# Triangle output: when the last pair of rows goes through norm, feed-forward and projections

## The chip, the cores and the metric

One Trainium2 chip, all eight of its cores. Each core runs the same program on its own copy of an image (four cores share one image, each rolled so that its own rows come first), without talking to the others. The metric is the device time in microseconds of the slowest core, the median of the runs shown.

## The reference

Four layers on x of 2 x 64 x 64 x 256 floats. Only the first matters here, and the first lines of the second:

```python
scores = einsum('bijhd,bjlhd->bijlh', q, k) / sqrt(dk)
att = softmax(scores, axis=2)
out = einsum('bijlh,bijhd,bjlhd->bilhd', att, v1, v2)
attn_out = out.reshape(B, N, N, D) @ Wo
h = layer_norm(x + attn_out, g_agg, be_agg)
h = layer_norm(relu(h @ W1 + b1) @ W2 + b2 + h, g_out, be_out)
# next layer: f, g, h are projections of this result, attention over all 4096 pixels
f, g, h = xf @ kernel_f, xf @ kernel_g, xf @ kernel_h
```

For each image row i (64 of them) and pixel l, attention gives 256 numbers; a row pair is then 128 pixels, one per partition, and goes through output projection, first norm, feed-forward, second norm and the three projections of the next layer.

## The kernel before, in words

The stage is the function `triangle_output` (lines 368 to 856). It works in 16 steps of four image rows, that is two pairs (m = 2s and 2s + 1, 32 pairs in all), and each step in 16 turns (`TURNS`). In a turn one product W of V2 and v1 is made, ten of sixteen by VectorE (line 827) and six by GpSimd (line 851), and TensorE multiplies it with the attention weights (line 573). `MINE` = 256 turns have such products.

Beside them, each pair goes through a chain of stages. Each stage has a number (lines 395 to 398), and `pair_at(turn, after)` (line 453) tells for which pair m the stage numbered `after` is due in a turn: pair m's stage stands in turn after + 17 + 8m. So the two pairs of a step are eight turns apart, and the last pairs, 30 and 31, run wholly or mostly after turn 256, where no products are left.

The stages of one pair, with engine and line:

- ATTN 0: output projection of the attention, TensorE, four matmuls (line 596), into the left half of the PSUM bank OUT. It waits for the first operation of STATS1 of the pair before and of STATS2 of the pair before (lines 593, 594).
- STATS1 1: VectorE adds x (line 796) and takes statistics (788, 790). ROOT1 2: ScalarE, square root (670). FACTORS1 3: VectorE (808, 810). NORM1 4: ScalarE writes hn (710).
- TURN1 5: TensorE transposes hn through the bank OVER (536). GAIN1 6: ScalarE applies gain and shift and writes hT (675); it waits until DOWN of the pair before has read hT (line 720).
- UPWARD 7: TensorE, 16 matmuls into the bank UP (606); it waits for COPY of the pair before (603). RELU 8: ScalarE (732). DOWN 10: TensorE, eight matmuls (615) and four that add hT (617), into the right half of OUT; it waits for STATS1 of the pair behind (613).
- STATS2 11, ROOT2 12, FACTORS2 13, NORM2 14: as before, with b2 added (802) and xn written (716), two slots.
- TURN2 15 (536), GAIN2 16 (675, writes x1T), PROJECT 17: TensorE, four matmuls with all three kernels (625) into UP. It waits for RELU of the pair behind (line 623).
- COPY 18: ScalarE copies the keys (739) and values (741) out of UP. TURN_FG 19 and COPY_FG 20, for odd pairs only: the keys of two pairs are transposed together (536) and copied (748).
- SyncE stores xn and the values one turn behind COPY (508, 510), and the transposed keys one turn behind COPY_FG (516). At the end it waits for all stores (523 to 525); then the next stage begins, whose first instruction on SyncE loads keys from what was stored (line 1000).

Every engine executes its program in order, and the order is written out by this turn loop: for each turn, the stages that are due, in the order of the engine's tuple. On TensorE (line 645) that is ATTN, TURN1, UPWARD, DOWN, TURN2, PROJECT, TURN_FG. On ScalarE (750, 751) GAIN1 and GAIN2 come first, then ROOT1, NORM1, RELU, ROOT2, NORM2, COPY, COPY_FG. On VectorE (831) STATS1, FACTORS1, STATS2, FACTORS2. Counting from turn 257, pair 30 has its stages at their own number, pair 29 at number - 8, and pair 31 at number + 8.

```python
m, rest = divmod(turn - after - TURNS - 1, TURNS // 2)
return m if rest == 0 and 0 <= m < PAIRS else None
```

The order on TensorE from turn 257 on is therefore, before the change (pair in brackets): ATTN (30), PROJECT (28), DOWN (29), TURN1 (30), UPWARD (30), TURN2 (29), ATTN (31), PROJECT (29), DOWN (30), TURN_FG (29), TURN1 (31), UPWARD (31), TURN2 (30), PROJECT (30), DOWN (31), TURN2 (31), PROJECT (31), TURN_FG (31).

Of the kernel before, what the change touches and what calls it, by code (L numbers as in the profile page):

```python
# [367 lines left out]
def triangle_output(nc, chip, x, kept, wo, w1, b1, w2, b2, g_agg, be_agg, g_out, be_out, w_fg, w_h,  # L368
# [12 lines left out]
    STEPS, PAIRS = N // QUAD, N // PAIR  # L381
    LC = 8
    NCH = N // LC
    TURNS = 2 * NCH
# [14 lines left out]

    NEXT = (2, 4)  # L400
    VALUES = 2
    with ExitStack() as ctx:
        def sb(name, shape, dt=F32):
            return ctx.enter_context(nc.sbuf_tensor(name, shape, dt))
# [36 lines left out]
        stats2, root2, factors2, norm2, xn_transposed, x1T_copied, fgh_done, fgh_copied = chip.sems(  # L441
            "stats2 root2 factors2 norm2 xn_transposed x1T_copied fgh_done fgh_copied")
# [10 lines left out]
        def pair_at(turn, after):  # L453

            m, rest = divmod(turn - after - TURNS - 1, TURNS // 2)
            return m if rest == 0 and 0 <= m < PAIRS else None

        def next_at(turn, after):

            for a in range(2):  # L460
                step, rest = divmod(turn - after - NEXT[a], TURNS)
                if rest == 0 and 0 <= step < STEPS - 1:
                    return 2 * (step + 1) + a
            return None
# [4 lines left out]
        with nc.Block() as block:  # L469
            @block.sync  # L470
            def _(sp):
# [28 lines left out]
                for turn in ALL:  # L500
                    m = pair_at(turn, STATS1 + 1)
                    if m is not None and m + XS < PAIRS:
                        sp.wait_ge(stats1, 2 * m + 1)
                        load_x(m + XS)
                    m = pair_at(turn, COPY + 1)
                    if m is not None:
                        sp.wait_ge(norm2, m + 1)
                        sp.dma_start(xn_dram[PAIR * m:PAIR * (m + 1)].rearrange("i l c -> (i l) c"), xn[:, m % 2, :]).then_inc(xn_stored[m % 2], 16)
                        sp.wait_ge(fgh_copied, 2 * m + 2)
                        sp.dma_start(h_dram[PAIR * m:PAIR * (m + 1)].rearrange("i l c -> (i l) c"), h_out[:, m % 2, :]).then_inc(fgh_stored[m % 2], 16)  # L510
                    m = pair_at(turn, COPY_FG + 1)
                    if m is not None and m % 2 == 1:
                        sp.wait_ge(fg_copied, m // 2 + 1)
                        for a in range(2):
                            at = slice(PAIR * (m - 1 + a), PAIR * (m + a))
                            sp.dma_start(fg_dram[:, at, :].rearrange("d i l -> d (i l)"), fg_out[a * FG:(a + 1) * FG, :]).then_inc(fg_stored, 16)
                    if turn % TURNS == 0 and 0 < turn // TURNS < STEPS - 1:
                        s = turn // TURNS + 1
                        sp.wait_ge(pv_done, (s - 1) * TURNS)
                        load_att(s)  # L520
                        load_inverse(s)
# [6 lines left out]
            def _(pe):  # L528
# [10 lines left out]
                def turn_x(m):  # L539
                    wait(pe, x_loaded[m % XS], 16 * (m // XS))  # L540
                    turn_over(x_in[:, m % XS], transposed, xT_copied, m)

                def first_values(m):
                    s, a = m // 2, m % 2
                    pe.wait_ge(xT_copied, m + 1)
                    wait(pe, w_done, (s - 1) * ND)
                    wait(pe, v1_copied, m)
                    for k in range(KC):
                        m_ = nc.tensor.matmul(psum[:, V1[s % 2], a * C:(a + 1) * C], xT[:, k, :], wv_sb[:, k, :],
                                              start=(k == 0), stop=(k == KC - 1))  # L550
                    m_.then_inc(v1_done, 1)
# [69 lines left out]
                def project(m):  # L621
                    pe.wait_ge(x1T_copied, m + 1)
                    pe.wait_ge(relu_done, min(m + 2, PAIRS))
                    for k in range(KC):
                        m_ = nc.tensor.matmul(psum[:, UP, 0:FG + C], x1T[:, k, :], wfgh_sb[:, k, :],
                                              start=(k == 0), stop=(k == KC - 1))
                    m_.then_inc(fgh_done, 1)
# [15 lines left out]
                picked = psum[:, PICKED, 0:KC * QUAD * LC].rearrange("p (t i g q) -> p t i g q", t=KC, i=QUAD, g=2)  # L643
                own_head = ident[:].rearrange("p (q i h) -> p h i q", q=4, i=QUAD)
                later = ((ATTN, attention_out), (TURN1, turn_hn), (UPWARD, upward), (DOWN, down), (TURN2, turn_xn), (PROJECT, project), (TURN_FG, turn_fg))
                turn_x(0)
                first_values(0)
                turn_x(1)
                first_values(1)
                for turn in ALL:  # L650
# [7 lines left out]
                    if (m := next_at(turn, 0)) is not None:  # L658
                        turn_x(m)
                    if (m := next_at(turn, VALUES)) is not None:  # L660
                        first_values(m)
# [5 lines left out]
            def _(act):  # L667
# [11 lines left out]
                def keep(n):  # L679

                    s, c = divmod(n, NCH)
                    act.wait_ge(o_picked, n + 1)
                    if c == 0:
                        wait(act, attn_done, 2 * (s - 1))
                    nc.scalar.activation(OT[:, s % 2, :, :, c * LC:(c + 1) * LC],  # L685
                                         psum[:, PICKED, 0:KC * QUAD * LC].rearrange("p (t i l) -> p t i l", t=KC, i=QUAD),
                                         ACT.Copy).then_inc(o_kept, 1)
# [6 lines left out]
                def v1_copy(m):  # L694

                    s, a = m // 2, m % 2
                    act.wait_ge(v1_done, m + 1)
                    wait(act, w_pool_done, (s - 1) * NP_)
                    nc.scalar.activation(v1[:, s % 2, a, :], psum[:, V1[s % 2], a * C:(a + 1) * C], ACT.Copy).then_inc(v1_copied, 1)  # L699
# [56 lines left out]
                for turn in ALL:  # L756
# [18 lines left out]
                    if turn % 2 == 0 and 0 < turn <= MINE:  # L775
                        keep(n - 1)
                    if (m := next_at(turn, VALUES + 1)) is not None:
                        v1_copy(m)
# [1792 lines left out]
def conv_sequence(nc, x, wq, wk, wv1, wv2, wo, w1, b1, w2, b2, g_agg, be_agg, g_out, be_out,  # L2571
# [29 lines left out]
    with ExitStack() as ctx:  # L2601
        chip = Chip(nc, ctx)
        with ExitStack() as triangle:
            kept = TriangleOperands(nc, triangle)
            with nc.cleanup_on_exit():
                prepare(nc, chip, corners, x3, x3_early)
                triangle_scores(nc, chip, x, wq, wk, wv1, wv2, kept, e_dram, inverse_dram)
            with nc.cleanup_on_exit():
                triangle_output(nc, chip, x, kept, wo, w1, b1, w2, b2, g_agg, be_agg, g_out, be_out, (kernel_f, kernel_g),
                                kernel_h, e_dram, inverse_dram, x1, fg, h)  # L2610
# [88 lines left out]
```

## Time and profile before

| what | value |
|---|---|
| median of 3 runs | 1761.64 us (1760.35 to 1762.5) |
| profiled execution, its own time | 1759.27 us |
| its span, slowest core (core 3) | 1757.4 us |
| spans of the eight cores | 1732.9 to 1757.4 us |
| this stage's products end, next stage starts (core 3) | about 732 us, 778.83 us |

The profile is of one execution. The span runs from the first to the last instruction of a core; the profiled execution's own time is 1.87 us longer, and the median of the runs is 2.37 us above that. TensorE's clock has two levels, 1.2 and 2.4 GHz, and a granted clock of 0.50 in a row is the lower one all the time, 1.00 the higher. In the timeline, a row gives the start, the time to the end of the last of its instructions, and in brackets the idle time before it and what ended it. Ends of matmuls are modelled.

### The profile page before, as it was taken

To read this page: it belongs to the slowest core of one execution; us is meant where nothing else is said; L and a number is where in the kernel's file an instruction comes from. 1 tells how busy PE (TensorE), PEld (TensorE's weight loads), DVE (VectorE), ACT (ScalarE), POOL (GpSimd) and SP (SyncE) were. 2 spreads that over 40 slices of the span, in tenths; PEclk is the share of its full clock that TensorE was granted. 3 is DMA by queue.
4 is the path that set the end of the run, shared out by engine and by line. 5 is a ranking of instruction groups with operands and counts; after the bars stand their busy time and mean duration, and the time that the engine had idled before them with its cause. 6 is when DMAs were issued, how large, how long until landed. Compare 5 with 4: busy or idle time off the path is not lost. (4 is left out here: it accounts for less than half of the span.)

```text
span 1757.4 us, 42423 instructions; the slowest of 8 cores (1732.9 to 1757.4 us)
## 1 busy us (share of the span) xinstructions
PE 1584.2 (90%) x17368; PEld 1389.4 (79%) x17368; DVE 1211.0 (69%) x1812; ACT 920.8 (52%) x2139; POOL 717.8 (41%) x315
## 2 busy tenths in 40 slices
PE   6997699999999999847999999999998999985677
PEld 5884488888888888735999999999987799873555
DVE  2337798888889898517876776787646686635565
ACT  3665245555555555435556556556656555552434
POOL 1002799889889988514211101101102211015541
PEclk9998899999999999966999999999999899996779
DMA  3336411111111111023700010000002302127982
GB/s 79 67 67 183 108 42 35 43 48 43 34 43 48 43 40 33 25 68 99 260 26 27 1 27 26 26 2 27 31 4 64 110 1 82 31 66 231 328 280 97
DMA packets 96705, 127.15 MB, mean 72 GB/s; under 512 B 19205, under 2 KB 78489, under 8 KB 96505
## 3 DMA queue, kind: packets, MB, share of 16 engines
q1 hardware_dynamic: 84617, 81.23, 16.6%
q0 software_dynamic: 11888, 43.13, 7.4%
q8 instruction: 141, 2.31, 0.5%
q14 instruction: 59, 0.48, 0.1%
HBM read 81.85 MB, written 42.47 MB: 71 GB/s over the span
## 5 line engine op out<-in xcount | busy, mean ns | idle before, releaser
L851 POOL TENSOR_TENSOR W_pool<-V,v 128x2048 f32<-128x2048 f32 x96 | 495.3, 5258 | 75.7 <-PE psum L573 46.6
L827 DVE TENSOR_TENSOR W<-V,psum 128x2048 f32<-128x2048 f32 x160 | 399.9, 2551 | 6.4 <-ACT v L699 6.4
L1109 PE MATMUL psum<-attention_V_hi,attention_e_hi 128*128 128x258 f32 x1024 | 293.6, 287 | 5.1 <-DVE layer_y L1246 4.0
L1113 PE MATMUL psum<-attention_V_hi,attention_e_lo 128*128 128x258 f32 x1024 | 289.9, 283 | 0.0
L1111 PE MATMUL psum<-attention_V_lo,attention_e_hi 128*128 128x256 f32 x1024 | 288.1, 281 | 0.0
L1289 DVE TENSOR_TENSOR attention_e_lo<-attention_e,attention_e_hi 128x512 fp32r<-128x512 f32 x256 | 184.7, 725 | 109.4 <-ACT attention_e_hi L1179 108.3
L1178 ACT ACTIVATE attention_e<-psum 128x512 f32<-128x512 f32 x256 | 153.2, 598 | 189.0 <-PE psum L1062 188.7
L1109 PEld LDWEIGHTS psum<-attention_V_hi,attention_e_hi 128*128 128x128 f32 x1024 | 194.3, 190 | 17.0 <-issue 6.5
L1111 PEld LDWEIGHTS psum<-attention_V_lo,attention_e_hi 128*128 128x128 f32 x1024 | 194.9, 190 | 9.8
L1113 PEld LDWEIGHTS psum<-attention_V_hi,attention_e_lo 128*128 128x128 f32 x1024 | 194.2, 190 | 0.0
L573 PE MATMUL psum<-W,att 128*32 128x256 f32 x2560 | 180.0, 401 | 5.4 <-DVE W L827 5.2
L1199 DVE TENSOR_REDUCE attention_tops<-psum 128x1 f32<-128x512 f32 x256 | 163.7, 686 | 26.5 <-PE psum L1044 26.1
L1335 POOL TENSOR_TENSOR attention_x_in<-attention_x_in,attention_gain_row 128x256 f32<-128x256 f32 x32 | 33.0, 1030 | 364.6 <-DVE attention_e_lo L1289 364.6
L1179 ACT ACTIVATE attention_e_hi<-psum 128x512 fp32r<-128x512 f32 x256 | 152.1, 594 | 0.0
L573 PEld LDWEIGHTS psum<-W,att 128*32 128x32 f32 x2560 | 129.1, 183 | 24.8 <-issue 14.0
L2509 DVE SCALAR_TENSOR_TENSOR dcn_blend<-dcn_pix,weight,dcn_blend 128x256 f32<-128x256 f32 x216 | 91.0, 480 | 48.2 <-ACT dcn_blend L2522 36.4
L772 ACT ACTIVATE o<-psum,inverse_sums 128x256 f32<-128x256 f32 x256 | 118.1, 539 | 6.8 <-PE psum L573 6.7
L2564 PE MATMUL psum<-dcn_w,dcn_bT 128*128 128x256 f32 x288 | 88.3, 436 | 36.3 <-issue 27.1
L685 ACT ACTIVATE OT<-psum 128x64 f32<-128x64 f32 x128 | 28.8, 225 | 164.1 <-PE psum L586 162.8
L573 PE MATMUL psum<-W_pool,att 128*32 128x256 f32 x1536 | 108.9, 390 | 3.9 <-POOL W_pool L851 3.5
L1062 PE MATMUL psum<-attention_Q,attention_K 98*128 98x512 f32 x256 | 102.8, 402 | 1.8 <-ACT attention_e_hi L1179 1.3
L1044 PE MATMUL psum<-attention_K,attention_Q 96*128 96x512 f32 x256 | 87.5, 430 | 18.5 <-DVE attention_Q L1189 13.9
(251 smaller groups left out, 3234.9 us busy)
## 6 DMA issues: line engine op xcount, KB each, us to landing
corners_dram<-attention_zeros SPq DMA_DIRECT2D x20, 512.0 KB, 16.1
e_dram<-S SPq DMA_DIRECT2D x16, 512.0 KB
att<-e_dram SPq DMA_DIRECT2D x64, 128.0 KB, 2.9
x_dram<-layer_y SPq DMA_DIRECT2D x10, 512.0 KB, 6.0
x_in<-in_x_dram SPq DMA_DIRECT2D x32, 128.0 KB, 2.2
x_in<-in_x_dram SPq DMA_DIRECT2D x64, 64.0 KB, 3.1
x_row<-in_x_dram SPq DMA_DIRECT2D x32, 128.0 KB, 2.2
x_dram<-xn SPq DMA_DIRECT2D x32, 128.0 KB, 2.2
```

The costliest lines, as they stand in the source:

```text
L573: m_ = nc.tensor.matmul(psum[32 * q:32 * q + QUAD * HEADS, SUMS[c % 2], g * C:(g + 1) * C], heads[:, :, c * LC + l], slot[:, l, :], start= ...
L772: m_ = nc.scalar.activation(o[:, n % 2, g * C:(g + 1) * C], psum[:, SUMS[n % 2], g * C:(g + 1) * C], ACT.Copy, scale=inverse[:, s, c, g:g ...
L827: nc.vector.tensor_tensor(W[:, w % WS], V2[:, c * LC:(c + 1) * LC, :], psum[:, V1[s % 2], None, a * C:(a + 1) * C].broadcast_to([P, LC, C] ...
L851: nc.gpsimd.tensor_tensor(W_pool[:, w % WP], V2[:, c * LC:(c + 1) * LC, :], v1[:, s % 2, a, None, :].broadcast_to([P, LC, C]), ALU.mult).t ...
L1062: nc.tensor.matmul(psum[:, 4 + k % 2, at], K[:, k * P:(k + 1) * P], Q[:, t % 2, at], start=True, stop=True).then_inc(scored, 1)
L1109: nc.tensor.matmul(psum[:, j, 0:C + 2], e_hi[:, k % RING, part], V_hi[:, k, :], start=first, stop=False)
L1111: nc.tensor.matmul(psum[:, j, 0:C], e_hi[:, k % RING, part], V_lo[:, k, :], start=False, stop=False)
L1113: m = nc.tensor.matmul(psum[:, j, 0:C + 2], e_lo[:, k % RING, part], V_hi[:, k, :], start=False, stop=final)
L1178: nc.scalar.activation(e[:, k % RING, at], psum[:, 4 + k % 2, at], ACT.Exp, scale=scale)
L1179: nc.scalar.activation(e_hi[:, k % RING, at], psum[:, 4 + k % 2, at], ACT.Exp, scale=scale).then_inc(raised, 1)
L1199: nc.vector.tensor_reduce(tops[:, j, c:c + 1], psum[:, bank, :], AX.X, ALU.max).then_inc(unit_free, 1)
L1289: nc.vector.tensor_tensor(e_lo[:, k % RING, at], e[:, k % RING, at], e_hi[:, k % RING, at].bitcast(F32), ALU.subtract).then_inc(split, 1)
```

## The change

Pair 31, and that pair alone, is due four turns behind pair 30 and not eight. Its projection gets one wait more, for the copies of pair 30 out of UP.

```diff
     NEXT = (2, 4)
     VALUES = 2
+    CLOSER = 4
...
         def pair_at(turn, after):
 
             m, rest = divmod(turn - after - TURNS - 1, TURNS // 2)
-            return m if rest == 0 and 0 <= m < PAIRS else None
+            if rest == TURNS // 2 - CLOSER and m == PAIRS - 2:
+                return PAIRS - 1
+            return m if rest == 0 and 0 <= m < PAIRS - 1 else None
...
                 def project(m):
                     pe.wait_ge(x1T_copied, m + 1)
                     pe.wait_ge(relu_done, min(m + 2, PAIRS))
+                    if m == PAIRS - 1:
+                        pe.wait_ge(fgh_copied, 2 * m)
```

Pair 31 then has its stages at number + 4, counting from turn 257. The order on TensorE becomes: ATTN (30), PROJECT (28), DOWN (29), ATTN (31), TURN1 (30), UPWARD (30), TURN2 (29), TURN1 (31), PROJECT (29), DOWN (30), UPWARD (31), TURN_FG (29), DOWN (31), TURN2 (30), PROJECT (30), TURN2 (31), PROJECT (31), TURN_FG (31). On ScalarE, from turn 261: NORM1 (30), ROOT2 (29), GAIN1 (30), ROOT1 (31), NORM2 (29), GAIN2 (29), NORM1 (31), RELU (30), GAIN1 (31), COPY (29), RELU (31), ROOT2 (30), COPY_FG (29), NORM2 (30), GAIN2 (30), ROOT2 (31), NORM2 (31), COPY (30), GAIN2 (31), COPY (31), COPY_FG (31). On VectorE: STATS1 (31), FACTORS2 (29), FACTORS1 (31), STATS2 (30), FACTORS2 (30), STATS2 (31), FACTORS2 (31).

## Rows read from the trace of the kernel before

**Rows 1.** Page, part 1: busy us (share of the span) and instructions of each engine.

```profile
PE 1584.2 (90%) x17368; PEld 1389.4 (79%) x17368; DVE 1211.0 (69%) x1812; ACT 920.8 (52%) x2139; POOL 717.8 (41%) x315
```

**Rows 2.** Cores: us from first to last instruction, mean granted TensorE clock.

```profile
core 1: 1755.0 us, clock 0.947
core 2: 1743.3 us, clock 0.950
core 3: 1757.4 us, clock 0.946
```

**Rows 3.** Stretches of core 3: us, busy us (instructions) by engine, clock, DMA.

```profile
742.00:756.00 14.00, 9.07 (x45) 6.99 (x42) 4.23 (x15) 5.89 (x19) 0.00 (x0) 0.88 0.07 22
752.00:756.00 4.00, 1.43 (x10) 0.93 (x8) 1.41 (x5) 1.28 (x5) 0.00 (x0) 0.99 0.13 41
756.00:760.00 4.00, 3.84 (x18) 3.60 (x18) 0.00 (x0) 0.56 (x2) 0.00 (x0) 0.58 0.13 41
```

**Rows 4.** Timeline of core 2: start us, us, engine, line, operation.

```profile
736.44 1.03 PE L596 MATMUL psum<-wo_sb,OT 128*128 128x256 f32 x4
...
737.51 0.42 DVE L796 TENSOR_TENSOR res<-psum,x_row 128x256 f32<-128x256 f32 x1 [5.69 <-PE psum L596]
...
742.15 0.42 DVE L802 TENSOR_TENSOR res<-psum,b_row 128x256 f32<-128x256 f32 x1 [2.72 <-PE psum L617]
...
743.52 0.79 ACT L675 ACTIVATE hT<-psum,shift,gain 128x128 f32<-128x128 f32 x2
...
744.36 2.05 PE L606 MATMUL psum<-hT,w_sb 128*128 128x128 f32 x16 [2.04 <-ACT hT L675]
...
746.25 0.38 PE L536 MATMUL psum<-ident,xn 128*128 128x128 f32 x2
...
746.67 0.81 ACT L675 ACTIVATE x1T<-psum,shift,gain 128x128 f32<-128x128 f32 x2 [1.87 <-PE psum L536]
747.37 1.14 ACT L732 ACTIVATE uT<-psum,b_sb 128x128 f32<-128x128 f32 x4
...
748.65 1.31 PE L625 MATMUL psum<-wfgh_sb,x1T 128*128 128x320 f32 x4 [1.16 <-ACT uT L732]
...
749.80 1.89 PE L615 MATMUL psum<-w_sb,uT 128*128 128x256 f32 x8
...
752.18 0.42 DVE L802 TENSOR_TENSOR res<-psum,b_row 128x256 f32<-128x256 f32 x1 [2.73 <-PE psum L617]
...
755.26 2.05 PE L606 MATMUL psum<-hT,w_sb 128*128 128x128 f32 x16 [0.90 <-ACT hT L675]
...
759.55 1.81 PE L625 MATMUL psum<-wfgh_sb,x1T 128*128 128x320 f32 x4 [2.02 <-ACT uT L732]
```

**Rows 5.** Timeline of core 3, the last pair to the next stage's first load.

```profile
767.12 0.42 DVE L802 TENSOR_TENSOR res<-psum,b_row 128x256 f32<-128x256 f32 x1 [12.26 <-PE psum L617]
...
769.08 0.60 ACT L716 ACTIVATE xn<-res,off,rs 128x256 f32<-128x256 f32 x1 [0.48 <-DVE off L810]
...
769.73 0.69 PE L536 MATMUL psum<-ident,xn 128*128 128x128 f32 x2 [2.65 <-ACT xn L716]
...
773.98 0.38 ACT L741 ACTIVATE h_out<-psum 128x256 f32<-128x256 f32 x1
...
775.23 1.07 SPq L516 DMA_DIRECT2D fg_dram<-fg_out  x2
778.83 0.32 SPq L1000 DMA_DIRECT2D attention_k_raw<-fg_dram  x1
```

**Rows 6.** Timeline of core 1, where most of this runs at half clock.

```profile
754.72 2.81 PE L606 MATMUL psum<-hT,w_sb 128*128 128x128 f32 x16 [0.90 <-ACT hT L675]
...
759.98 2.47 PE L625 MATMUL psum<-wfgh_sb,x1T 128*128 128x320 f32 x4 [2.02 <-ACT uT L732]
...
762.24 3.62 PE L615 MATMUL psum<-w_sb,uT 128*128 128x256 f32 x8
...
769.11 0.44 PE L536 MATMUL psum<-ident,xn 128*128 128x128 f32 x2 [2.64 <-ACT xn L716]
```

## The prediction

> **What bounds the kernel now.** I read the page first: TensorE is busy for 90% of the span [rows 1], but the change touches only the tail of this stage, after the last attention product. So I asked for the spans of the cores (the metric is the slowest, core 3, with core 1 second [rows 2]), then for stretches of that tail, and then for its instructions in order of time on cores 2, 3 and 1. From 742 to 756 us TensorE is busy 9.07 of 14 us, and the other engines less; from 752 to 756 it is busy 1.43 of 4 [rows 3]. Nothing is full there: the tail is a chain of short steps that hand on to each other, and its length is latency. Its end counts in full, since the next stage's first load is issued only 3.60 us after the last store of this one (778.83 less 775.23) [rows 5], with no other work of the core left to hide it.
>
> I call pair 30 "30" and the last pair "31". The tail's turns are counted from turn 257, where attention output of 30 stands. Now, 31 runs at stage number plus 8, after the change at stage number plus 4; 28, 29 and 30 stay.
>
> **The change, part by part.** Nothing is added to the arithmetic. All of pair 31 moves: 41 TensorE matmuls (4 of attention output, 16 up, 12 down, 4 of the projection, 5 transposes), its ScalarE and VectorE steps, and on SyncE its two row stores and the two pairs of key rows; its x rows are loaded long before. Up to turn 260 the program is the same. I walk the path at full clock with core 2's rows, where that stretch ran at full clock [rows 4]; cores 2 and 3 are together until 744.
>
> First half. (a) Attention output of 31 now precedes the transposes of 30. It waits for the first VectorE operation of second statistics of 29, which starts at 742.15 and takes 0.42: it starts at about 742.62. Its four matmuls take 1.03, of which 0.16 overlaps the next, as where the projection of 1.31 is followed after 1.15 (748.65, 749.80). So 30's transposes start at 743.49, its gain 0.42 later (as 746.25 to 746.67) at 743.91 instead of 743.52: **0.4 late**. (b) The up matmuls of 30 and the transposes of 29 follow 0.4 late, and ScalarE then has norm 1 of 31 before relu of 30: an operation of 0.60 of which about 0.1 overlaps: **0.5 more**. Norm 1's own input is there in time: statistics 1 of 31 start at 743.7 and the stretch from statistics to norm takes 1.96 (767.12 to 769.08 [rows 5]), against 747.8. (c) So projection of 29 and down of 30 start 0.9 late, down at 750.73 for 749.80. (d) Behind it stands the gain of 31, which must wait for down of 30 to finish reading hT: 2.38 after its start (749.80 to 752.18), 753.11. It is a new wait in effect, and the copies of 29's projection, ready since 750.9, are queued behind it on ScalarE; up of 31 waits for those copies. Gain 0.70 until the next operation (746.67 to 747.37), the first copy holds the second back by about 0.12, an estimate, and the second takes 0.38 [rows 5] and 0.05 of handover: up of 31 starts at **754.36 instead of 755.26**. Today that place is taken by another chain (down, statistics, root, the key copy of 29, transposes, gain) of 5.46.
>
> Second half. (e) Today relu of 31 comes after the transposes and gain of 30, and down of 31 after projection of 30: 1.89 + 0.42 + 0.70 + 1.28 + 1.15 = 5.44 from up to down at full clock, by the starts in [rows 4]. Changed: up 2.05, handover 0.04, relu to the next matmul 1.28: 3.37. **2.07 saved**, so down of 31 starts 3.0 earlier. (f) Transposes, gain and projection of 30 now lie beside the statistics of 31. From down's end: 0.42, 0.85 and 1.15 make 2.4, while 31's transposes come 2.61 after its statistics start (767.12 to 769.73 [rows 5]). So at full clock they are hidden, by only 0.2. If the cover is gone: at half clock the projection holds TensorE for 2.26 (759.98 to 762.24 [rows 6]) and the transposes some 0.3 more, so 31 waits about 0.9 to 1.2. (g) The new wait in the projection of 31 asks for copies of 30. On ScalarE these stand before the gain of 31, which the projection needs anyway, so it can't end last; as an extra instruction I bound it by nothing below and by one handover between engines, the 0.05 from 742.57 to 742.62 used in (a), above, and take 0. (h) SyncE: 30's stores move behind norm 2 of 31 and in front of 31's; at 763 to 764 us they are issued long before 31's h copy. DMAs are the same in number and nothing waits on them but the stage's end. POOL has no work left and is passed by nothing.
>
> Full-clock sum: -0.4 - 0.5 + 1.8 + 2.1 = **3.0 us saved**.
>
> **The clock term.** On core 3 the granted clock is 0.99 from 752 to 756, with TensorE at work for 1.43 us of the four, and 0.58 in the next four [rows 3]; on core 1 the up matmuls of 31 take 2.81 for 2.05 and later ones twice their full-clock time [rows 6]. Less full-clock work on the path is worth more when it would have run at half clock. Core 1, walked with its clock falling when it does now, late in its up of 31: that up is at 754.72 - 0.90 = 753.82, now at full clock; down of 31 at 757.19 for 762.24, 5.05 earlier; at half clock down's first eight matmuls take 3.62, its last four and the transposes of 30 about 1.1 more (estimated from the 0.44 of two transposes), together 4.7, gain 0.86, projection 2.26, so transposes of 31 start at 765.0 for 769.11, 4.1 earlier, and a tenth or two goes to the copies of 30. That gives **3.9**. The other ends: if half clock costs projection of 30 its 0.9 and gives nothing else, 2.1. If the stretch up to the statistics of 31 stays at full clock on core 3: its statistics would start today at 755.26 + 5.44 + 2.38 = 763.1 and do at 767.12, so 4.0 are there to win and the gain is 7.0. I take 3.9, because core 1 is the row nearest to core 3's case: half clock in the later part of the tail and full before.
>
> Against the profiled execution (1759.27 us, span 1757.4) that gives 1755.4; the median shown is 2.37 above that execution, so the forecast is 1761.64 - 3.9 = **1757.7 us**.
>
> **Rivals.** A, the forecast: the tail shortens by 2.1 to 5, next stage unchanged. B, **the clock holds**: the waits around 752 to 756 are filled, so TensorE isn't let down before the last projection. For it: the clock fell right after the emptiest stretch. Against: other waits of about a microsecond remain, and cores differ. Most of 7.0, say 6.0: 1755.6. The Trainium skill's page "TensorE: Matmul & The Clock Gate", section "HAM oscillation — how this bites in real kernels", says that waits between short bursts of matmuls bring the array back to half rate for the next burst; by that rule the closer order tends to B, and 1755.6 would be the time. The trace agrees as to the fall, 0.99 to 0.58 behind a stretch of waits [rows 3], and is silent on whether these shorter waits suffice. C, **the gain is lost further on**: the next stage's loads go out earlier on eight cores whose ends lie closer, or its clock comes back no sooner, or the wait in (d) is longer than walked; against it, its start is issue after landing and shifts as a whole. Gain under 0.7: 1761.2. D, slower: **half clock falls on the joined chain** of (b) to (d). At half clock a projection goes from 1.31 to 2.47; scaled so, up of 30 and of 31 cost 1.6 more each, attention output of 31 0.9, projection of 29 1.1, down of 30 and of 31 1.9 each, together 9.0, and 0.9 from (f). Core 3 loses 4.0 up to the statistics of 31 already. 9.9 - 4.0 - 3.0 = 2.9 slower: 1764.5. It decides from 3.0 us of additional half-clock time; against it, this stretch has more work per microsecond than today. That the change does nothing can be left out: the turn of 31 alone is altered, and no condition bypasses it.
>
> **How the numbers follow.** A change of 0.2% (3.5 us, to 1758.1) is about what a measurement of this kernel can tell from none. Chances: A 0.50 (own range 1756.6 to 1759.6), B 0.30, C 0.13, D 0.07. Faster by over 0.2%: a bit over half of A and all of B, 0.56. Slower by over 0.2% (past 1765.2): less than half of D, and what I have not thought of, 0.05. The rest, 0.39, is within 0.2%. The range, 1754.4 to 1760.9, takes in B nearly to its 7.0, A and part of C.
>
> **What would show it.** Unchanged instructions up to 742.1; attention output of 31 before 30's transposes near 742.6; down of 30 0.9 later; the gain of 31 starting as down of 30 ends, and 29's copies right behind it; up of 31 some 0.9 earlier; down of 31 before 30's transposes; 30's projection beside 31's statistics; the first load of the next stage 3 to 4 us earlier on every core. I am wrong if up of 31 isn't earlier than today, if TensorE's half clock spreads over 744 to 757, or if the next stage starts earlier but the end doesn't move.

## The result, and the profile after

The changed kernel takes 1755.11 us in the median (1748.13 to 1776.55, nine runs) against 1762.50 for the kernel before in the same nine rounds; the ratio is 0.9952, 95% interval 0.9931 to 0.9974. In some runs the cores of one die, or of both, take longer at a lower granted clock; these are left out of the ratio and of all means and medians of runs below. The ratio says 8.5 us faster, between 4.6 and 12.2. Forecast were 3.9, and 1757.7 us.

The profiled execution took 1754.06 us, 5.2 less than the one before. Its cores, as [rows 2]:

```profile
core 1: 1743.2 us, clock 0.952
core 2: 1745.7 us, clock 0.950
core 3: 1752.3 us, clock 0.952
```

The stretches of the tail on core 3, as [rows 3] (columns: us, busy us and instructions by engine, granted clock, DMA share, GB/s). In the second, TensorE works 2.56 us of the four where it worked 1.43, and in the third the clock is 1.00 where it was 0.58:

```profile
742.00:756.00 14.00, 8.97 (x56) 7.29 (x55) 3.74 (x13) 5.54 (x16) 0.00 (x0) 1.00 0.06 20
752.00:756.00 4.00, 2.56 (x19) 2.27 (x18) 1.03 (x3) 1.20 (x4) 0.00 (x0) 1.00 0.07 25
756.00:760.00 4.00, 2.87 (x19) 2.46 (x18) 0.38 (x2) 2.10 (x7) 0.00 (x0) 1.00 0.06 16
```

The timeline of the tail on core 3, as [rows 4] and [rows 5]; lines are three to five further on than in the kernel before. The attention output of 30, the same in both kernels, starts here at 736.78 for 736.44 [rows 4], and up of pair 29 ahead of it at 734.67 for 734.33, so 0.34 comes off before times are compared:

```profile
736.78 1.03 PE L599 MATMUL psum<-wo_sb,OT 128*128 128x256 f32 x4
...
742.50 0.42 DVE L807 TENSOR_TENSOR res<-psum,b_row 128x256 f32<-128x256 f32 x1 [2.73 <-PE psum L620]
...
743.07 1.10 PE L599 MATMUL psum<-wo_sb,OT 128*128 128x256 f32 x4 [0.61 <-DVE res L807]
...
744.42 0.81 ACT L680 ACTIVATE hT<-psum,shift,gain 128x128 f32<-128x128 f32 x2 [0.46 <-PE psum L539]
...
745.29 2.05 PE L609 MATMUL psum<-hT,w_sb 128*128 128x128 f32 x16 [0.90 <-ACT hT L680]
...
748.30 0.60 ACT L715 ACTIVATE hn<-res,off,rs 128x256 f32<-128x256 f32 x1
748.79 1.14 ACT L737 ACTIVATE uT<-psum,b_sb 128x128 f32<-128x128 f32 x4
...
750.08 1.31 PE L630 MATMUL psum<-wfgh_sb,x1T 128*128 128x320 f32 x4 [0.69 <-ACT uT L737]
...
751.23 1.89 PE L618 MATMUL psum<-w_sb,uT 128*128 128x256 f32 x8
...
753.66 0.81 ACT L680 ACTIVATE hT<-psum,shift,gain 128x128 f32<-128x128 f32 x2 [3.73 <-PE psum L620]
...
754.36 0.22 ACT L744 ACTIVATE fg_rows<-psum 128x64 f32<-128x64 f32 x1
754.47 0.39 ACT L746 ACTIVATE h_out<-psum 128x256 f32<-128x256 f32 x1
...
755.00 2.02 PE L609 MATMUL psum<-hT,w_sb 128*128 128x128 f32 x16 [1.44 <-ACT h_out L746]
...
758.26 1.99 PE L618 MATMUL psum<-w_sb,uT 128*128 128x256 f32 x8 [1.13 <-ACT uT L737]
...
760.74 0.42 DVE L807 TENSOR_TENSOR res<-psum,b_row 128x256 f32<-128x256 f32 x1 [1.90 <-PE psum L620]
...
761.82 1.34 PE L630 MATMUL psum<-wfgh_sb,x1T 128*128 128x320 f32 x4 [0.90 <-ACT x1T L680]
...
762.69 0.60 ACT L721 ACTIVATE xn<-res,off,rs 128x256 f32<-128x256 f32 x1 [0.48 <-DVE off L815]
...
763.34 0.44 PE L539 MATMUL psum<-ident,xn 128*128 128x128 f32 x2 [0.18 <-ACT xn L721]
...
764.68 1.34 PE L630 MATMUL psum<-wfgh_sb,x1T 128*128 128x320 f32 x4 [0.90 <-ACT x1T L680]
...
767.28 1.07 SPq L519 DMA_DIRECT2D fg_dram<-fg_out  x2
770.88 0.32 SPq L1005 DMA_DIRECT2D attention_k_raw<-fg_dram  x1
```

Read it as the walk of the prediction. 742.50 is the first operation of second statistics of 29, 743.07 the attention output of 31 behind it, 744.42 the gain of 30, 745.29 up of 30. On ScalarE norm 1 of 31 (748.30) now stands ahead of relu of 30 (748.79). Down of 30 starts at 751.23. Gain of 31 starts at 753.66, when down of 30 has read hT, the two copies of 29 queue right behind it (754.36, 754.47), and up of 31 starts at 755.00. Down of 31 starts at 758.26, ahead of the transposes of 30; projection of 30 (761.82) lies beside the statistics of 31 (760.74). Every matmul has its full-clock duration, the last projection too: 1.34 where it was 2.50. The next stage starts at 770.88, where it was 778.83. Two lines of core 3 before, up of 30 and projection of 31, for comparison:

```profile
744.38 2.59 PE L606 MATMUL psum<-hT,w_sb 128*128 128x128 f32 x16 [2.04 <-ACT hT L675]
...
771.32 2.50 PE L625 MATMUL psum<-wfgh_sb,x1T 128*128 128x320 f32 x4 [0.90 <-ACT x1T L675]
```

A measure without the cores' different starts is the time from up of 29 to the first load of the next stage, for each core: called the tail below. In this pair of profiles its mean over the eight cores falls from 44.46 to 36.90 us.

### The profile page after: what moved, and what is told of

Its sections match the earlier page's. It is cut to its first block and busy times, and to the rows that moved or that the text cites. A ratio compares the mean times of both kernels' runs of the same rounds, so it can differ in the third digit from the quotient of the medians.

```text
span 1752.3 us, 42423 instructions; the slowest of 8 cores (1729.0 to 1752.3 us)
## 1 busy us (share of the span) xinstructions
PE 1578.8 (90%) x17368; PEld 1381.9 (79%) x17368; DVE 1216.1 (69%) x1812; ACT 922.4 (53%) x2139; POOL 720.7 (41%) x315
## 5 line engine op out<-in xcount | busy, mean ns | idle before, releaser
L832 DVE TENSOR_TENSOR W<-V,psum 128x2048 f32<-128x2048 f32 x160 | 404.0, 2575 | 6.5 <-ACT v L704 6.5
L1896 PE MATMUL psum<-window_V_hi,window_e_hi 128*128 128x258 f32 x352 | 102.1, 290 | 1.0 <-DVE layer_y L2040 0.5
```

Source lines behind the costliest of these rows:

```text
L832: nc.vector.tensor_tensor(W[:, w % WS], V2[:, c * LC:(c + 1) * LC, :], psum[:, V1[s % 2], None, a * C:(a + 1) * C].broadcast_to([P, LC, C] ...
```

## The experiments

Mean tails are over the eight cores of one profile. A core at granted clock 1.00 up to the end of its last projection gives the path alone; the rest of a mean is what half clock costs.

**1. The kernel before, with its waits filled.** Idle-time matmuls, written to a PSUM bank that nothing reads, stand at the start of the functions of TensorE's program, ahead of their waits:

```diff
+FILL = {(UPWARD, 30): 4, (PROJECT, 29): 1, (TURN1, 31): 3, (UPWARD, 31): 1,
+        (PROJECT, 30): 4, (TURN2, 31): 5, (PROJECT, 31): 1}
+def fill(stage, m):
+    for _ in range(FILL.get((stage, m), 0)):
+        nc.tensor.matmul(psum[:, V1[0], 0:C], ident[:], wo_sb[:, 0, :], start=True, stop=True)
...
 def upward(m):
+    fill(UPWARD, m)
     pe.wait_ge(hT_copied, m + 1)
...
```

> The kernel before, its order untouched, with 19 idle-time matmuls (0.44 us each at full clock, into a PSUM bank that nothing reads) put ahead of the waits of TensorE in the tail. Theory 'clock': the order gave about 3 us at full clock and the rest, some 5 us on the slowest core, is half clock that vanished because the waits of the tail got shorter. Then work in the waits alone brings it back: granted clock 1.00 or nearly from 757 to 765 us on every core (it was 0.50 to 0.86), the second-last projection at 1.31 us and not 2.47, the next stage's first load at 773 to 775 us on average over the cores (it was 778.4), 3 to 5 us less in all, some 1757 to 1759. Rival 'path': the clock is a bystander and the order did all of it. Then the next stage starts no earlier than 778, and the matmuls can only cost, up to 2 us where a wait was shorter than they are.

Measured: ratio 0.9981 (0.9950 to 1.0012), unclear by itself. The profile is clear. Core 3, windows and then timeline (753.70 is filling, 756.87 up of 31, 761.16 and 762.31 projection of 30 and down of 31):

```profile
752.00:756.00 4.00, 3.59 (x21) 2.96 (x20) 1.41 (x5) 1.06 (x4) 0.00 (x0) 1.00 0.10 33
756.00:760.00 4.00, 3.54 (x25) 3.03 (x25) 0.00 (x0) 2.11 (x6) 0.00 (x0) 1.00 0.17 49
```

```profile
753.70 1.46 PE L543 MATMUL psum<-wo_sb,ident 128*128 128x256 f32 x6
...
756.87 2.05 PE L613 MATMUL psum<-hT,w_sb 128*128 128x128 f32 x16 [0.46 <-ACT hT L686]
...
761.16 1.31 PE L634 MATMUL psum<-wfgh_sb,x1T 128*128 128x320 f32 x4 [0.29 <-ACT uT L743]
...
762.31 1.89 PE L623 MATMUL psum<-w_sb,uT 128*128 128x256 f32 x8
...
774.83 0.32 SPq L1011 DMA_DIRECT2D attention_k_raw<-fg_dram  x1
```

All eight cores have 1.00 from 744 to 765 us, and the next stage starts at 774.38 on average. On the four cores at 1.00 from 735 on the tail lasts 38.88 to 38.90 us: the order of before at full clock, with the filling hidden. The mean over all cores is 39.56 for 44.46 in the profile shown first. So **4.9 us of that tail were half clock which filling alone takes away** (4.0 against the 43.5 that three profiles of the kernel before average, below), and the waits, not the amount of useful work, brought it. The rival 'path' is out. (Projection of 30 to down of 31 is 1.15, up to down of 31 5.44, as walked.)

**2. The changed kernel, with its shorter waits filled** (nine such matmuls).

> The changed kernel with 9 such matmuls ahead of its own, shorter waits. Theory 'clock': it is at full clock already on the slowest core, so they give at most what the two stretches at 0.81 to 0.87 still cost on four of the cores (1 to 1.6 us there), and nothing on the slowest: ratio to the changed kernel within 0.1%, that is about 0.995 to the kernel before. Rival: more filling gives more, since the clock term isn't used up: another 2 us or more. If they land on the path, it is up to 1 us slower than the changed kernel.

Measured: ratio 0.9936 (0.9894 to 0.9977), an interval that holds the changed kernel's 0.9952. Six of eight cores are at 1.00 from 735 to 765 us and take 36.16 to 36.24 us; two have 0.81 from 735 to 744, a stretch that was not filled, and take 37.7 and 37.8. The mean is 36.58. So the path at full clock is 36.2, and **the order by itself saves 38.9 - 36.2 = 2.7 us** (walked: 3.0). Up of 31 comes 20.3 us after up of 29 where it came 20.9: 0.6 saved, walked 0.9. From there to the next stage it is 15.9 for 18.0: 2.1 saved, walked 2.07.

**3. Closer in the first half only.**

```diff
-            if rest == TURNS // 2 - CLOSER and m == PAIRS - 2:
+            if after <= RELU + 1 and rest == TURNS // 2 - CLOSER and m == PAIRS - 2:
                 return PAIRS - 1
-            return m if rest == 0 and 0 <= m < PAIRS - 1 else None
+            if after <= RELU + 1 and m == PAIRS - 1:
+                return None
+            return m if rest == 0 and 0 <= m < PAIRS else None
```

> The last pair is closer only up to its relu; from its down projection on it stands eight turns behind again, as before. By the walk the first half of the change gives 0.9 us at full clock and the second 2.07: on each core at full clock down of the last pair stands behind projection of pair 30 again, 1.15 us and more later, and relu of 31, now ahead of it, keeps part of the second gain (relu 1.28 and gain 0.70 no longer in front): so about 1 us of the 2.07 comes back as a loss, and the next stage starts 1 to 2 us later than in the changed kernel if the clock stays up. Theory 'clock': the longer wait between relu and statistics brings half clock back on some cores, another 1 to 4 us on those. Rival 'path': only the 1 to 2 us.

Measured: ratio 1.0009 (0.9968 to 1.0050), mean tail 44.09: 7.2 us more than the whole change in the first pair of profiles. I expected 1 to 2 for the path, and the path gives more, for a reason that I had not seen. Core 0, where up of 31 to down of 31 ran at full clock:

```profile
757.24 2.02 PE L611 MATMUL psum<-hT,w_sb 128*128 128x128 f32 x16 [1.44 <-ACT h_out L748]
...
759.30 1.14 ACT L739 ACTIVATE uT<-psum,b_sb 128x128 f32<-128x128 f32 x4 [2.20 <-PE psum L611]
760.32 0.31 ACT L677 ACTIVATE sd<-mv,eps 128x1 f32<-128x1 f32 x1
...
761.11 0.60 ACT L723 ACTIVATE xn<-res,off,rs 128x256 f32<-128x256 f32 x1 [0.31 <-DVE off L817]
...
763.10 1.34 PE L632 MATMUL psum<-wfgh_sb,x1T 128*128 128x320 f32 x4 [0.90 <-ACT x1T L682]
...
764.28 1.89 PE L620 MATMUL psum<-w_sb,uT 128*128 128x256 f32 x8
```

Relu of 31 (759.30) stands ahead of root 2 of 30 (760.32) on ScalarE, and norm 2, transposes, gain and projection of 30 (763.10) follow from there. Down of 31 waits behind that projection: 7.04 us after up of 31, where it was 5.44 before and 3.26 with the whole change. That is 3.8 of the 7.2. The other part is clock: on core 1 projections of 30 and 31 both run at half of it:

```profile
760.61 2.50 PE L632 MATMUL psum<-wfgh_sb,x1T 128*128 128x320 f32 x4 [0.90 <-ACT x1T L682]
...
771.05 2.50 PE L632 MATMUL psum<-wfgh_sb,x1T 128*128 128x320 f32 x4 [0.90 <-ACT x1T L682]
```

So the first half alone is worth nothing: at full clock its tail would be 20.3 + 7.04 + 12.5 = 39.9 us, an estimate from up of 31 as in experiment 2, the 7.04, and down of 31 to the next stage as in experiment 1; that is 1.0 longer than the order before. It pays only because down of 31 goes first. It also says where the clock is kept: up of 31 runs at full clock on all eight cores (2.02), as with the whole change, but the last projection takes 1.75 to 2.50 on all eight. The emptier stretch is now the one between up of 31 and projection of 30, and the fall comes behind it or later.

**4. Five turns behind**, `CLOSER = 3` (the pair is 8 - CLOSER turns behind).

> The last pair five turns behind its neighbour, not four. Norm 1 of 31 then comes behind relu of 30 on ScalarE, and the copies of 29 stand ahead of the gain of 31: both terms that I priced in the first half, 0.5 and 0.55 us, should go, while down of 31 now shares its turn with the transposes of 30 and still goes first. By the walk up of 31 starts about 1 us earlier than with four turns and the next stage too: 771.3 us on average over the cores (four turns: 772.3), 0.5 to 1 us less in all. Rival: the clock falls again where it was filled, and it is 1 to 3 us slower than with four turns.

Measured: ratio 0.9959 (0.9927 to 0.9990), mean tail 38.84. In the first half the order is as expected and the saving half of it, in the second the order is not. Core 6, where up of 29 started at 735.10:

```profile
748.71 1.14 ACT L737 ACTIVATE uT<-psum,b_sb 128x128 f32<-128x128 f32 x4
749.70 0.63 ACT L715 ACTIVATE hn<-res,off,rs 128x256 f32<-128x256 f32 x1
...
754.88 2.01 PE L609 MATMUL psum<-hT,w_sb 128*128 128x128 f32 x16
...
763.06 0.22 ACT L744 ACTIVATE fg_rows<-psum 128x64 f32<-128x64 f32 x1 [0.99 <-PE psum L630]
763.18 0.38 ACT L746 ACTIVATE h_out<-psum 128x256 f32<-128x256 f32 x1
763.44 0.60 ACT L721 ACTIVATE xn<-res,off,rs 128x256 f32<-128x256 f32 x1
```

Norm 1 of 31 (749.70) is now behind relu of 30, and up of 31 comes at 754.88, 19.8 us after up of 29: 0.5 saved for the walked 1. (Down of 30 comes only 0.3 earlier, since the transposes of 31 now stand in front of it, and from there to up of 31 it is 0.25 less.) But in the second half norm 2 of 31 (763.44) stands behind the copies of 30 (763.06, 763.18), which wait for the projection of 30: its projection starts 3.75 us after that of 30, where it was 2.86. That loses 0.9. Besides, six of eight cores have 0.87 from 744 to 757 us, and the last projection takes 1.46 to 2.47 on seven. So the rival holds, by 1.9 us in the tail against the first profile of four turns (1.6 against the mean of three) and with an order as its second cause; the run times can't tell it from four turns.

**5. Five turns up to relu, four from down on**, to have both terms.

```diff
-            if rest == TURNS // 2 - CLOSER and m == PAIRS - 2:
+            if rest == TURNS // 2 - CLOSER + (after <= RELU + 1) and m == PAIRS - 2:
```

> The last pair five turns behind up to its relu and four turns behind from its down projection on. With five turns throughout, up of the last pair came 0.5 us earlier (at full clock 19.8 us after up of pair 29, with four turns 20.3), but norm 2 of the last pair then stood behind the copies of pair 30 on ScalarE and its projection 0.9 us further back. Theory: each term is an order on ScalarE, so they can be had apart: from up of pair 29 to the next stage's first load 35.6 to 35.7 us on a core at full clock (four turns: 36.2), and no more than 0.5 us in the time, which the times alone can't tell. Rival: the wait ahead of projection of 29 (five turns had 0.87 granted from 744 to 757 us on six of eight cores, four turns on two) costs 1.2 us on most cores, and it is slower than four turns.

Measured: ratio 0.9968 (0.9953 to 0.9983). Core 2, the one at 1.00 up to the last projection, with up of 29 at 736.26:

```profile
756.05 2.01 PE L609 MATMUL psum<-hT,w_sb 128*128 128x128 f32 x16
...
763.72 0.60 ACT L721 ACTIVATE xn<-res,off,rs 128x256 f32<-128x256 f32 x1 [0.48 <-DVE off L815]
764.23 0.22 ACT L744 ACTIVATE fg_rows<-psum 128x64 f32<-128x64 f32 x1
...
771.92 0.32 SPq L1005 DMA_DIRECT2D attention_k_raw<-fg_dram  x1
```

Up of 31 is 19.8 us behind, norm 2 of 31 (763.72) ahead of the copies of 30, and the tail 35.66, as expected of the path. But six cores have 0.87 from 744 to 757, 37.3 to 39.1 us, and the mean is 37.28: the half microsecond is given back to the clock. The rival had the fall right; slower than four turns (mean 37.2) it isn't.

**6. The same, with its waits filled** and three matmuls ahead of the stage's last pick.

> The same with idle-time matmuls ahead of the waits, three of them ahead of the last pick of the stage, where cores had 0.81 granted from 735 to 744 us. Theory 'clock': granted 1.00 on all cores up to 765 us, 35.6 to 35.8 us from up of pair 29 to the next stage on every core, 1.0 to 1.3 us less than the changed kernel on average over the cores (36.9), ratio to before about 0.993. Rival: the fall from 735 to 744 is not set by that wait, and some cores keep 0.81 and 1.2 to 1.5 us.

Measured: ratio 0.9961 (0.9926 to 0.9995). The clock is 1.00 on all eight cores from 735 to 765, as it is in the next experiment, which has the same three; in the twelve profiles without them 25 of 96 core tails had 0.81 to 0.89 from 735 to 744, none to six in a profile. So that fall too comes with a wait that can be filled. All tails are alike, 36.88 to 36.94: 1.2 us longer than the path of 35.66, because two of the fillings stood where this order has no wait (two matmuls ahead of the transposes of 31, one ahead of its up). The 35.6 to 35.8 that I expected is missed by that. It is no gain on the changed kernel.

**7. Filling up to the first scores of the next stage** (seven matmuls after the last transposes, 30 of 128 columns in the next stage).

> The changed kernel with its waits filled and, besides, seven idle-time matmuls after the last transposes of the stage and 30 short ones (128 columns) ahead of the next stage's first scores. The next stage starts with TensorE at 0.50 until about 820 us. Theory 'the tail is its own case': from 780 to 800 VectorE is busy nearly all the time and matmuls wait for it, so a faster array shortens that stretch by 2 us at most, and there is less than 0.1% to gain over the filled tail alone (ratio to before 0.993 to 0.994). Rival: the half clock of that stretch is on the path: 800 to 820 us goes at full clock, and 5 us or more are gained (ratio 0.990 or less).

Measured: ratio 0.9964 (0.9933 to 0.9995). Core 3, the changed kernel, experiment 2 and then this one:

```profile
780.00:800.00 20.00, 15.85 (x30) 8.16 (x30) 19.84 (x31) 8.26 (x12) 6.11 (x6) 0.59 0.44 144
```

```profile
780.00:800.00 20.00, 16.52 (x30) 8.73 (x30) 19.84 (x31) 7.87 (x12) 9.60 (x9) 0.50 0.58 177
```

```profile
770.00:780.00 10.00, 7.64 (x62) 7.07 (x62) 2.29 (x6) 7.22 (x9) 6.49 (x4) 1.00 0.77 162
780.00:800.00 20.00, 15.71 (x30) 8.11 (x30) 19.84 (x31) 8.35 (x12) 10.10 (x9) 0.59 0.57 160
```

The clock is 1.00 until the scores start and 0.59 again behind it. VectorE does the same 31 instructions and is busy 19.84 of 20 us in all three, at 0.50 as at 0.59. But the filling did not hold the clock through the stretch that the rival is about: over the eight cores it is 0.51 to 0.63 from 780 to 800 us (changed kernel: 0.50 to 0.59) and 0.53 to 0.68 from 800 to 820 (0.54 to 0.64). So no gain beyond the tail shows, and what full clock from 780 to 820 would be worth was not tested.

**8. Without the added wait** in the last projection.

> The changed kernel without the wait that it adds in the last projection; the same order is given by ScalarE's program, where the copies of 30 stand ahead of the gain of the last pair. Expected: no difference, gain of the last pair to its projection 0.86 us with and without. Rival: the wait costs an instruction's time, 0.05 us or more between the two.

Measured: gain to projection of 31 is 0.86 on all cores with and without it. The wait costs nothing. This is the changed kernel in effect, and its tails are 36.20 to 39.52, mean 38.52: six cores are below 1.00 from 735 to 744 and six from 744 to 757 (0.81 to 0.89), none from 757 to 765.

**9 to 12. Two more profiles of either kernel.**

> The kernel before once more, for a second profile of its tail. Theory 'clock': half clock comes back in the same place, that is granted 0.50 to 0.86 from 757 to 765 us on all or nearly all cores, and from up of pair 29 to the next stage's first load 42 to 47 us, mean near 44.5. Rival: the place differs from one execution to the next, and single cores are at 1.00 there, with 39 us.

> The same as the second profile of the kernel before: mean 43 to 46 us from up of pair 29 to the next stage's first load, no core at 1.00 from 757 to 765 us.

> The changed kernel once more, for a second profile. Theory: 1.00 from 757 to 765 us on all cores, 36.2 us where the whole tail is at full clock and up to 39.6 where 735 to 744 and 744 to 757 have 0.81 and 0.87, mean 37 to 38.6. Rival: half clock returns in the second half of the tail on some cores, above 40 us.

> The same as the second profile of the changed kernel: mean 37 to 38.6 us, every core at 1.00 from 757 to 765 us.

Mean tails, before: 44.46, 43.50, 42.58 us (the third is below the 43 to 46 that I expected). After: 36.90, 37.19, 37.58. From 757 to 765 us 23 of 24 core tails of before have 0.50 to 0.86; the one that has 1.00, core 0 of the third profile, lasted 39.50, and I had expected none:

```profile
757.00:765.00 8.00, 5.38 (x33) 4.65 (x34) 0.00 (x0) 3.37 (x11) 0.00 (x0) 1.00 0.13 40
```

All 24 of the changed kernel have 1.00 there. So the mean gain is 43.5 - 37.2 = 6.3 us: 2.7 by the order, 3.6 by the clock (6.0 and 3.3 if experiment 8 counts as a fourth profile of the changed kernel). Against the paths of 38.9 and 36.2 half clock cost 4.6 us before and costs 1.0 now. Only the end of the tail is free of it: from 744 to 757 us 11 of 24 core tails of the changed kernel have 0.87, where 7 of 24 of the kernel before had 0.78 to 0.88. The prediction had named half clock spreading over this stretch as a sign against it; 11 and 7 are too few to say that it spread. Such a tail with nothing else amiss lasts 37.8 to 37.9 us for 36.2, so rival D's fall came on about half the cores, at 1.6 to 1.7 us each and not at the 9.9 of its sum. The mean span over the eight cores falls by 5.2 (1744.5 to 1739.3) and the mean start of the next stage by 5.65 (777.96 to 772.31).

Every run has the span of each core, not only the profiled one, and these spans say how much of a shorter tail reaches the whole program. For each kernel the mean span over its eight cores, averaged over its runs (7 to 11) and taken from that of the kernel before in the same rounds (20 runs for experiments 1 to 4, 16 for 5 to 7), beside the tail:

| experiment | mean tail, us | less than 43.5 by | mean span less by |
|---|---|---|---|
| 1, before, filled | 39.6 | 4.0 | 3.7 |
| 2, changed, filled | 36.6 | 6.9 | 6.8 |
| 3, first half only | 44.1 | -0.6 | -1.0 |
| 4, five turns | 38.8 | 4.7 | 4.9 |
| 5, five, then four | 37.3 | 6.2 | 6.1 |
| 6, the same, filled | 36.9 | 6.6 | 5.2 |
| 7, filled to the scores | 36.2 | 7.3 | 7.3 |

The whole program follows the tail, within 0.4 us in six of seven. Experiment 1, which its ratio alone left unclear, is borne out by it.

## Why the prediction was wrong, step by step

**Right.** What bounds the tail, and that its end counts in full. (a) 30's gain 0.4 late: measured 744.42 less 0.34, 0.56 late. (b) Norm 1 of 31 ahead of relu of 30, 0.5: relu (748.79 less 0.34, for 747.37) is 1.1 late in all, so 0.5. (c) Down of 30 0.9 late: 751.23 less 0.34 is 1.1 later than 749.80. (d) The gain of 31 waits for down of 30 and the copies of 29 are queued behind it: as written, 0.14 longer than walked (0.05 to the gain, 0.09 from there to up of 31). Together the first half saves 0.6 and not 0.9, from several handovers each 0.05 to 0.1 longer than taken. (e) 2.07: up to down of 31 is 3.26 for 5.44, 2.2 saved, of which 0.1 goes again behind down; 2.1 for the second half. (f) Projection of 30 is hidden: norm 2 of 31, not TensorE, releases its transposes (763.34), after TensorE had been idle for 0.18, the 0.2 of the walk. (g) The new wait is free. (h) No store is late: the next stage starts 3.60 us after the last stores, as before.

**The step that failed is the clock term.** I walked core 1 "with its clock falling when it does now" and got 0.9 us for it, 3.9 in all, and gave the case in which the clock holds 0.30. Core 1 gained 8.0 (44.21 to 36.20): 2.7 by the order and 5.3 by the clock. The mean of three profiles is 3.6 for the term where I took 0.9. The error is in taking the place of the fall as given while moving the work in front of it. Nor was core 1 as near to core 3 as I said, "half clock in the later part of the tail and full before": core 3 had 0.88 from 742 to 756 [rows 3], and up of 30 took 2.59 us for 2.05 there. The rows that I quoted said otherwise: 0.58 followed a stretch with 1.43 us of work in four, and that stretch is just what the change fills. Experiment 1 shows it without the change: same order, waits filled, no half clock from 744 to 765. Experiment 3 fills that stretch too and opens one behind it, and the fall comes there or later. Rival B was the mechanism, and its 6.0 us is about what the tail gained (6.3). The Trainium skill's rule in "TensorE: Matmul & The Clock Gate", "HAM oscillation — how this bites in real kernels", that waits between short bursts bring the half rate, pointed the same way, and by experiment 1 the trace agrees: 0.50 to 0.86 with the waits, 1.00 with them filled. It agrees in kind: the example there has waits of 3 to 5 us for a DMA behind bursts of about 2 us, and here no single wait of TensorE from 737 to 765 us was longer than 2.04, so a row of short ones was enough. I had given it less weight than a row read for another order.

That the median of 1755.11 lies inside my range of 1754.4 to 1760.9 is no credit to the walk: the range was drawn wide enough to take in most of B, and 0.9952 of the 1761.64 that the forecast started from is 1753.2, outside it.

**What stays open.** The ratio says 8.5 us, the profiles 5 to 6.3. The interval (4.6 to 12.2) holds both. The spans on record narrow it without closing it. Averaged over seven runs of the changed kernel the mean over the eight cores is 1738.9; over the 20 and 16 runs of the kernel before in the two later comparisons it is 1746.2 and 1745.2, 6.3 to 7.3 more, on other rounds. The slowest core's span, averaged over the same runs, is 1752.5 for 1760.8 and 1759.2, 8.3 and 6.7 more, but the medians of the times, 1755.0 for 1760.1 and 1760.4, lie only 5.0 to 5.4 apart. So the mean core gained about what its tail gained. Whether the slowest of the eight, another core from run to run, gained more was not settled. Nor does any run fill one wait alone, so which of them brings each fall is not shown, only that they do together.

## What to carry to other kernels

In a tail or a ramp where TensorE waits in every step, price the order and the clock as two terms: walk the path at full clock, then look which waits come ahead of the stretches at half clock, and ask whether the change fills or opens them; don't leave the fall where it was. A few idle matmuls put into the waits of the unchanged kernel measure the second term alone, as long as each wait is longer than what is put into it: where it wasn't, the matmuls cost their full time (experiment 6, 1.2 us). And when one chain is moved closer to another, write out the order of each in-order engine for both halves: a half that looks like a gain of its own (experiment 3) can be worth nothing until the other is moved as well.

## What the runs showed of the hardware

How often TensorE falls to its lower level (1.2 of 2.4 GHz) differs between cores and executions of the same program: tails of the kernel before took 39.5 to 46.96 us, those of the changed one 36.17 to 39.49 (39.52 with experiment 8). From 737 to 765 us, where it fell on 23 of 24 cores before the change, no single wait of TensorE was above 2.04 us. With the waits filled they agreed to 0.1 us on all eight cores (36.21 to 36.27 in experiment 7, 36.88 to 36.94 in experiment 6). Filling did not stretch the useful matmuls around it: projections stayed at 1.31 to 1.34. Where VectorE was busy 19.84 of 20 us, TensorE's granted clock of 0.50 or 0.59 made no difference to what VectorE got done, 31 instructions either way (experiment 7).
